# A 2-round tile of a sparse graph attention layer: its second search and its half block moved to the end of the groups

**Profile.** One profiled execution on the slowest core, in us unless ns is written; L12 is line 12 of the kernel. 1 busy time (PEld: TensorE's weight loads), 2 busy tenths in 40 slices (PEclk: granted clock), 3 DMA queues, 4 the chain that ended last, 5 costly groups with the idle time before them and its releaser, 6 DMA issues.

```text
span 174.4 us, 2554 instructions; the slowest of 8 cores (168.2 to 174.4 us)
## 1 busy us (share of the span) xinstructions
PE 130.5 (75%) x681; PEld 80.6 (46%) x681; DVE 111.6 (64%) x332; ACT 58.6 (34%) x104; POOL 51.7 (30%) x59
## 2 busy tenths in 40 slices
PE   0000199995908999679899956899899999999940
PEld 0000199942403344145378421755444744999940
DVE  0198966698493989998791988956356253121681
ACT  0025972971007362391810216301322313322100
POOL 0000580177712616530082575307170000000000
PEclk9999999999985899999999999999999999996995
DMA  3997999931118801110010085104120000000001
GB/s 108 227 295 269 327 360 237 315 136 55 51 32 241 333 12 45 36 39 4 2 42 20 3 284 198 45 0 47 15 49 15 0 2 2 4 0 4 17 21 26
DMA packets 4484, 17.08 MB, mean 98 GB/s; under 512 B 1024, under 2 KB 1952, under 8 KB 3824
## 3 DMA queue, kind: packets, MB, share of 16 engines
q1 hardware_dynamic: 2880, 12.19, 22.5%
q0 software_dynamic: 1584, 4.66, 9.9%
HBM read 14.67 MB, written 2.18 MB: 97 GB/s over the span
## 4 chain that ended last, share of the span: by engine, by line
PE 44%; DVE 20%; DMA 13%; DVEq 8%; issue 7%; POOL 2%; SPq 2%; another core or an unknown queue 1%; ACT 1%; ACTq 0%; POOLq 0%
PE ps_x L650 13%; DMA weights<-weights_in 10%; DVE cand_val L956 6%; PE ps_sum L691 5%; DVE top_idx L977 4%; PE ps_scoreT L662 3%; DMA h_edge<-h_table,edge_col 3%; PE ps_scoreT L656 3%; DVEq L978 3%; DVE relu_z L1028 3%; PE ps_misc L720 2%; PE ps_x L731 2%; PE ps_scoreT L824 2%; PE ps_score L674 2%; POOL h_edge L435 2%
## 5 line engine op out<-in xcount | busy, mean ns | idle before, releaser
L435 POOL DMA_INDIRECT h_edge<-h_table,edge_col x44 | 43.2, 983 | 54.7 <-PE ps_x L650 18.9
L650 PE MATMUL ps_x<-hT,weights 128*128 128x512 f32 x88 | 45.8, 638 | 7.2 <-DVE relu_z L1028 6.4
L1028 DVE TENSOR_TENSOR relu_z<-ps_x,neg_x1T 128x512 f32<-128x512 f32 x44 | 29.5, 687 | 21.2 <-PE ps_x L650 19.6
L650 PEld LDWEIGHTS ps_x<-hT,weights 128*128 128x128 f32 x88 | 15.8, 200 | 20.7 <-issue 20.7
L824 PE MATMUL ps_scoreT<-weights 128*128 128x1 f32 x16 | 3.5, 352 | 21.2 <-DMA weights<-weights_in 21.2
L496 ACT ACTIVATE scoreT<-ps_scoreT 128x512 f32<-128x512 f32 x11 | 6.6, 597 | 38.0 <-PE ps_scoreT L662 34.2
L977 DVE FIND_INDEX8 top_idx<-best,adj 128x8 uint32<-128x3328 f32 (+1 forms) x6 | 17.1, 2848 | 0.0
L956 DVE MAX8 cand_val<-adj 128x8 f32<-128x416 f32 (+2 forms) x35 | 14.1, 477 | 0.9 <-issue 0.9
L824 PEld LDWEIGHTS ps_scoreT<-weights 128*128 128x128 f32 x16 | 3.5, 331 | 21.2 <-issue 21.2
L691 PE MATMUL ps_sum<-prob_ring,h_edge 128*128 128x64 f32 (+1 forms) x88 | 11.5, 274 | 0.7 <-DVE prob_ring L1051 0.6
L691 PEld LDWEIGHTS ps_sum<-prob_ring,h_edge 128*128 128x128 f32 x88 | 10.7, 191 | 2.7 <-issue 2.7
(11 more groups left out here) (173 smaller groups left out, 175.4 us busy)
## 6 DMA issues: line engine op xcount, KB each, us to landing
adj<-adj_in SPq DMA_DIRECT2D x3, 1664.0 KB, 11.1
h_table<-h_all SPq DMA_DIRECT2D x2, 576.0 KB, 6.0
weights<-weights_in SPq DMA_DIRECT2D x1, 1026.0 KB, 16.8
x_all<-x_in SPq DMA_DIRECT2D x1, 832.0 KB, 7.1
const<-const_in SPq DMA_DIRECT2D x1, 710.0 KB, 12.8
h_edge<-h_table,edge_col POOLq DMA_INDIRECT x44
x_all<-x_in SPq DMA_DIRECT2D x1, 576.0 KB, 9.8
last_weights<-last_in SPq DMA_DIRECT2D x1, 576.0 KB
```

What stands on the lines that cost most here:

```text
L435: pool.indirect_dma_start(h_edge[b][:, c, :], None, h_table, bass.IndirectOffsetOnAxis(ap=edge_col[b][:, c:c + 1], axis=0)).then_inc(s_gat ...
L650: T.matmul(ps_x2[s % XR][:], w2[:, h * D:(h + 1) * D], hT[g % 2][:], start=True, stop=True).then_inc(s_x2, 1)
L1028: V.tensor_tensor(relu_z[s % ZB][:].rearrange("p (u s) -> p u s", s=slot), ps_x2[s % XR][:].rearrange("p (u s) -> p u s", s=slot), units[: ...
```

**Starting point.**

| what | value |
|---|---|
| time, median of 3 (lowest to highest) | 180.77 us (176.82 to 181.15) |
| profiled execution: its time, span of its slowest core | 175.99 us, 174.4 us |
| busy over the span: PE, DVE, ACT, POOL | 130.5, 111.6, 58.6, 51.7 us |
| chain that ended last, by engine | PE 44%, DVE 20%, DMA 13%, DVE's queue 8% |
| PE in 52 to 57 us, after 4.69 us idle | granted clock 0.50 |
| PE in 115 to 154 us | busy 37.8 of 39 us, granted clock 1.00 |
| the tail, 161 to 174.4 us | PE 6.85, DVE 7.52, ACT 1.35 us busy |

**Task.**

```python
h = maximum(layernorm(x), 0)                       # x: [3327, 128]
for each of 4 heads:                               # w1, w2, Wlin: [128, 128], a: [128]
    x1, x2 = h @ w1, h @ w2
    s = leaky_relu(x1[:, None, :] + x2[None, :, :], 0.01) @ a
    s = exp(tanh(s / 8) * 8) * adj                 # adj: [3327, 3327], sparse, denser in the first rows
    out = leaky_relu((s / s.sum(-1)) @ h @ Wlin.T, 0.01)
return x + concat(heads) @ w
```

**Patch.** The second block of T_MID (block 3, half a block) is searched at g = 7 and becomes the last group; the second half of T_B, last before, goes to g = 8 and shares a batch with the first. The maxima of T_B move from g = 2 to g = 1, the searches of blocks 4 and 5 one and two groups forward, and the overflow flags of all tiles are made at g = 3. The tail takes its tiles in the order T_A, T_B, T_MID, T_HEAVY, and the sums of the last group have a tile of their own that is multiplied with Wlin separately. Buffers, sums of weights and waits follow the new order (not shown).

```diff
@@ -69,19 +69,21 @@
 HALF = [(T_HEAVY, 1), (T_MID, 1)]
 NBLK = len(BLOCKS)
 HALVES = [1 if block in HALF or block[0] == OV else 2 for block in BLOCKS]
-GROUPS = [(0, 0), (0, 1), (1, 0), (2, 0), (2, 1), (3, 0), (4, 0), (4, 1), (5, 0), (6, 0), (5, 1)]
+GROUPS = [(0, 0), (0, 1), (1, 0), (2, 0), (2, 1), (4, 0), (4, 1), (5, 0), (5, 1), (6, 0), (3, 0)]
 NG = len(GROUPS)
 OV_ROWS_AT = 7
-BATCHES = [(0, 1), (2,), (3, 4), (5,), (6, 7), (8,), (9,), (10,)]
+BATCHES = [(0, 1), (2,), (3, 4), (5, 6), (7, 8), (9,), (10,)]
 NBAT = len(BATCHES)
 KEEP_BUSY = 6
-RUNS = [(T_HEAVY, (0, 1), 0, CH), (T_MID, (2, 3), 0, CH), (T_A, (4,), 0, CH), (T_B, (5,), 0, GC), (OV, (6,), 0, OV_CH),
-        (T_B, (7,), GC, CH)]
-RUN_B0, RUN_OV, RUN_LAST = 3, 4, 5
-SEQ = (T_MID, T_A, T_B, T_HEAVY)
-DEN = {T_HEAVY: 0, T_MID: 1, T_A: 2, OV: 3, T_B: 4}
+RUNS = [(T_HEAVY, (0, 1), 0, CH), (T_MID, (2,), 0, CH), (T_A, (3,), 0, CH), (T_B, (4,), 0, CH), (OV, (5,), 0, OV_CH),
+        (T_MID, (6,), 0, GC)]
+RUN_B, RUN_OV, RUN_LAST = 3, 4, 5
+SEQ = (T_A, T_B, T_MID, T_HEAVY)
+DEN = {T_HEAVY: 0, T_MID: 1, T_A: 2, T_B: 3, OV: 4}
+DEN_LAST = 5
+SPREADS = (0, 1, 2, 4, 5, 6, 3)
 PARTS = 8 // OV_SLOT
 OV_SOURCES = [(t, r, z) for t in range(4) for r in range(1, ROUNDS[t]) if r >= BASE[t] or (t, r) in HALF
...
@@ -278,7 +280,7 @@
         ps_den = ps_x2[2]
-        ps_lin = {T_MID: ps_x2[0], T_A: ps_hT, T_B: ps_scoreT, T_HEAVY: ps_x2[1]}
+        ps_lin = {T_MID: ps_scoreT, T_A: ps_hT, T_B: ps_x2[0], T_HEAVY: ps_x2[1]}
         ps_y = [ps_sum] + [ps_lin[t] for t in SEQ[:-1]]
...
@@ -342,11 +344,11 @@
                       d_pT_ps, d_pT, d_agg, d_mean, d_lin, d_slope, d_leaky, d_y_ps, d_y, d_out)
-        MISC = ["perm0", "perm1", "perm2", "perm3", "perm4", "ov_pos", "ov_rec", "perm5", "ov_hT", "perm6", "ov_x1",
-                "ov_lin1", "ov_edge_lin1", "bad", "den_first", "den_ov", "den_rows", "den_b1", "den_last"]
+        MISC = ["perm0", "perm1", "perm2", "perm4", "perm5", "ov_pos", "ov_rec", "ov_hT", "perm6", "ov_x1", "ov_lin1", "perm3",
+                "ov_edge_lin1", "bad", "den_first", "den_ov", "den_rows", "den_m1", "den_last"]
         PIECES = ((17, XT), (0, 9), (9, 17))
-        PERM_AT = {1: 3, 3: 4, 5: 5, 6: 6}
-        EDGES_AT = {0: 2, 2: 3, 4: 4, 6: 5, 7: 6}
+        PERM_AT = {2: 4, 3: 5, 6: 6, 7: 3}
+        EDGES_AT = {0: 2, 3: 4, 4: 5, 7: 6, 8: 3}
         STEPS = NG * H
         def misc_no(use):
...
             def gather(g):
                 b, half = GROUPS[g]
-                pool.wait_ge(s_idx, b + 1)
+                pool.wait_ge(s_idx, SPREADS.index(b) + 1)
                 if g > 1:
                     pool.wait_ge(s_x2, H * (g - 2) + 1)
...
@@ -801,13 +805,19 @@
                 pe.wait_ge(s_evac, run + 1)
                 if t == T_HEAVY:
                     pe.wait_ge(s_heavy, 1)
-                if t in (T_MID, T_HEAVY):
+                if t in (T_B, T_HEAVY):
                     pe.wait_ge(s_relu, STEPS)
                 for h in range(H):
                     T.matmul(ps_lin[t][:, h * OUT_N[t]:(h + 1) * OUT_N[t]], wlinT[:, h * D:(h + 1) * D],
                              row_sum[:, h, OUT_AT[t]:OUT_AT[t] + OUT_N[t]], start=(h == 0), stop=False,
                              skip_group_check=True)
+
+            def last_times_wlin():
+                pe.wait_ge(s_evac, RUN_LAST + 1)
+                for h in range(H):
+                    T.matmul(ps_lin[T_MID][:, h * P:h * P + HU], wlinT[:, h * D:(h + 1) * D], last_sum[:, h, :], start=False,
+                             stop=False, skip_group_check=True)
             def times_w(k):
                 t = SEQ[k]
...
                 if g == 9:
                     check_found()
                 if g == 10:
-                    chunk_weight_sums("den_first", ((0, 0, CH), (1, 0, GC), (2, 0, CH), (3, 0, GC), (4, 0, CH), (5, 0, GC)))
+                    chunk_weight_sums("den_first", ((0, 0, CH), (1, 0, GC), (2, 0, CH), (4, 0, CH), (5, 0, CH)))
                 linear2(g)
                 if g == 4:
                     overflow_records()
...
@@ -892,19 +902,20 @@
             chunk_weight_sums("den_ov", ((6, 0, OV_CH),))
             transpose_scores(NG - 1)
             times_wlin(T_A, 2)
-            times_wlin(T_MID, 1)
+            times_wlin(T_B, RUN_B)
             overflow_wlin()
-            weight_sums("den_rows", (T_HEAVY, T_MID, T_A, OV), 2)
+            weight_sums("den_rows", (*range(DEN[OV]), DEN[OV]), 2)
             aggregate(NBAT - 1, 0)
             weight_sums_of_rows()
+            times_wlin(T_MID, 1)
             times_wlin(T_HEAVY, 0)
+            add_overflow(T_A)
+            add_overflow(T_B)
+            chunk_weight_sums("den_m1", ((3, 0, GC),))
+            last_times_wlin()
+            times_w(0)
             add_overflow(T_MID)
-            add_overflow(T_A)
-            chunk_weight_sums("den_b1", ((5, GC, CH),))
-            times_wlin(T_B, RUN_LAST)
-            times_w(0)
-            add_overflow(T_B)
-            weight_sums("den_last", (T_B,), 3)
+            weight_sums("den_last", (DEN_LAST,), 3)
             times_w(1)
             add_overflow(T_HEAVY)
             times_w(2)
...
             def spread(b):
                 t, r = BLOCKS[b]
-                if b >= 2:
-                    dve.wait_ge(s_misc, misc_no(f"perm{b - 2}") + 1)
+                k = SPREADS.index(b)
+                if k >= 2:
+                    dve.wait_ge(s_misc, misc_no(f"perm{SPREADS[k - 2]}") + 1)
                 mask, _, _, _, upc, slot = of_units(t)
                 values = rec_ov if t == OV else best[t][:, r, :]
                 for to, of_unit in ((spread_val, values[:, 0:slot]), (spread_col, top_col[b][:, 0:slot])):
-                    last = V.tensor_tensor(to[b % 2][:].rearrange("p (u s) -> p u s", s=slot),
+                    last = V.tensor_tensor(to[k % 2][:].rearrange("p (u s) -> p u s", s=slot),
                                            of_unit[:, None, :].to_broadcast((P, upc, slot)),
                                            mask.rearrange("p (u s) -> p u s", s=slot), ALU.mult)
...
@@ -1238,23 +1252,23 @@
                     edges(2)
                     maxima(T_A, 0, SEGS[T_A])
                 if g == 1:
-                    find(3)
+                    best_eights(T_A, 0, 3)
+                    maxima(T_B, 0, SEGS[T_B])
                 if g == 2:
-                    maxima(T_B, 0, SEGS[T_B])
+                    find(4)
                 if g == 3:
-                    find(4)
-                if g == 5:
                     find(5)
                 if g == 6:
                     heavy_rows()
                     overflow_columns()
                     spread(6)
                 if g == 7:
+                    find(3)
+                if g == 8:
                     count_found(T_HEAVY)
                     count_found(T_MID)
                     count_found(T_A)
                     count_found(T_B)
-                if g == 8:
                     dve.wait_ge(s_count, 4)
                     check_found()
                 relu_step(H * g + 2)
@@ -1266,15 +1280,11 @@
                     add_lin1(g - 1)
                 if g == 4:
                     overflow_hots(1)
-                if g == 1:
-                    best_eights(T_A, 0, 3)
                 if g == 2:
-                    overflow_flags(T_HEAVY)
-                    overflow_flags(T_MID)
-                    overflow_flags(T_A)
+                    best_eights(T_B, 0, 3)
                 if g == 3:
-                    best_eights(T_B, 0, 3)
-                    overflow_flags(T_B)
+                    for t in range(4):
+                        overflow_flags(t)
                     overflow_distances()
                 if g == 7:
                     overflow_lin1()
```

More of the change, by code:

```diff
@@ L236, in build_program @@
         prob_unit = [prob_ring[k % PB] for k in range(NBAT)]
-        hv_sum = sb("hv_sum", [P, H, P])
+        hv_sum, last_sum = sb("hv_sum", [P, H, P]), sb("last_sum", [P, H, HU])
         row_sum, row_den = sb("row_sum", [P, H, ROWS]), sb("row_den", [P, H, ROWS])
@@ L241, in build_program @@
         ov_unit, ov_lin = sb("ov_unit", [P, H, P]), sb("ov_lin", [P, H, D])
-        den16, den_pick = sb("den16", [OV_UPC, 5, CH * H]), sb("den_pick", [P, 5, CH, H])
-        den_unit, den_inv_row = sb("den_unit", [P, 5, H]), sb("den_inv_row", [P, 4, H])
+        den16, den_pick = sb("den16", [OV_UPC, 6, CH * H]), sb("den_pick", [P, 6, CH, H])
+        den_unit, den_inv_row = sb("den_unit", [P, 6, H]), sb("den_inv_row", [P, 4, H])
         den_more = sb("den_more", [P, H])
@@ L515, in copy_run @@
                 sums = ps_sum[:].rearrange("p (c h u) -> p h c u", c=n_chunks, h=H)[:, :, lo:hi, :]
-                if t in (T_MID, T_A, T_B):
+                if r == RUN_LAST:
+                    to = last_sum[:]
+                elif t in (T_MID, T_A, T_B):
                     to = row_sum[:, :, OUT_AT[t] + units.start:OUT_AT[t] + units.stop]
@@ L520, in copy_run, with copy_weight_sums @@
```

(52 more changed lines are left out.)

**After the run.** New time over old: 1.072, so slower.

The kernel after takes 191.37 us (median of 10 runs, 189.31 to 193.57) where the kernel before takes 179.97 us (10 runs, 176.82 to 181.94): ratio 1.072, interval 1.062 to 1.083. In some executions one die is slower than the other at a lower clock: ratios given with an interval leave these out, ratios of two medians do not (without them the early load gives 1.049, both edits 1.038 and the fillers 1.056, from one or two runs each), and the profiled executions of both edits, of the product moved ahead and of the fillers are such ones.

A forecast was written before the change was run, and what follows sets the result against it. Bound until about 109 us by VectorE's searches, then the overflow block's loads, afterwards by gapless TensorE. 2.5 + 1.0 + 0.4 + 0.9 = +4.8 us gave 181.6 (from 176.8) or 185.6 (from the median); taken 182.6 us, range 178 to 187.

The forecast's parts named there:

- All four terms of the sum: VectorE idling for the fourth tile +2.5 us, TensorE's clock +1.0, search in the eighth group +0.4, tail +0.9.
- the fourth, of the tail: Behind the last aggregation: a full-width Wlin product moves there, the half-width one replacing the last saves nothing; +0.9 us.
- this step: Before the overflow flags: VectorE reaches the fourth tile near 59.2 us and idles until about 61.7 us; +2.5 us.
- That the delay would pass whole through flags, records and gather: From overflow flags to the gather releasing TensorE at 109.26 us: VectorE's +2.5 us arrives undiminished.
- It was to end about when TensorE asks for its permutation: Eighth group: the search put there, some 4.6 us with its spread, ends about when its permutation is wanted; +0.4 us.
- The step was right in kind: At the gather: TensorE's wait grows from 1.7 to perhaps 5 us; half a chance of a clock drop, +1 us.
- The step that failed: In the tail: the sum held only +0.9 us for the Wlin products, with no term for the clock.
- The batch of weights saved: Tail: one batch fewer of tanh, exp and weights is off the path; no term in the sum.

The follow-up runs named there:

- the early load: Kernel after with the fourth adjacency tile's load started one gather sooner; 186.68 us against 178.53 us before, ratio 1.046.
- both edits: Kernel after with the fourth tile's load one gather sooner and the second tile's second search put back to g = 5; 185.33 us, ratio 1.038.
- the product moved ahead: Kernel after with the second tile's full-width Wlin product moved ahead of the last aggregation; 188.30 us, ratio 1.060 (1.018 to 1.101).
- the fillers: Kernel after with three idle 128x512 products on TensorE ahead of its wait for the eighth group's gather; 189.21 us, ratio 1.062.

**Why the prediction was wrong.**

The direction was right, if barely called (slower 0.46, within 2% 0.42). The size was not: +4.8 us and 178 to 187 us were forecast, and the kernel takes 191.4 us, 11.4 us more in the medians and 11.1 us more in the mean end of the cores. The forecast of 182.6 us also started from 177.8 us, 2.2 us below the median of the kernel before (180.0 us). All four terms of the sum came out larger than forecast; the fourth, of the tail, lacked a part: it had the moved product nearly right and put the clock of the tail at nothing.

**The main cause is that VectorE stands still for a load.** The maxima of the fourth tile were moved one group forward, to where that tile had not landed: VectorE waited 3.3 us for it on average, 0.1 to 6.3 us by core, and the stretch up to the overflow flags grew by 3.6 of the 11.1 us. With the load started one gather sooner the wait was gone, that stretch took 34.2 instead of 38.8 us, the last result came 2.7 us sooner, and the kernel took 186.7 us (178.5 before it). The prediction had this step and put it at 2.5 us, from one core: VectorE at the tile at 59.2 us, the tile usable at 61.7 us. On the slowest core the tile was usable at 61.7 us as forecast, but VectorE stood there from 57.1 us on, so it waited 4.6 us. The load is asked for by a gather's landing and VectorE arrives by its own chain, so the wait differs by core; the metric takes the slowest core. That the delay would pass whole through flags, records and gather was right: the stretch from the scan to the transposes behind the gather is 25.6 us in both kernels.

**The search placed at g = 7.** It was to end about when TensorE asks for its permutation, +0.4 us. Measured +1.7 us from the overflow's x1 product in g = 7 to the first sums of weights. The permutation does not wait for the search alone: it shares a PSUM bank with the overflow's products, and VectorE frees that bank only behind the search, two maxima of x1 + x2 and the score addition. TensorE stood 0.7 to 0.8 us at that point on seven cores and 1.4 us on one, and the permutation's own matmuls, which stood ahead of this stretch before, take another 0.4 us of it. With the search put back to g = 5 the stretch fell from 29.6 to 28.1 us (27.8 before).

**The clock behind the gather.** The step was right in kind, 1 us for half a chance of a fall. In the kernel before no core lost any clock between the transposes of g = 7 and the overflow's x1 product (7.4 us); in the kernel after TensorE was at 1.2 GHz for part of that stretch on six of eight cores, and the mean was 9.7 us, +2.3 us. The wait directly ahead of the transposes was 3.1 us on average (1.9 to 5.2 us; the prediction feared 5 us), 1.1 us before (0.1 to 2.2 us). Its length alone does not tell the cores apart: two that waited 2.9 and 3.2 us kept their clock, and the one that waited least, 1.9 us, lost most. Fillers that kept TensorE busy ahead of the wait gave 7.1 us at 2.4 GHz on five of eight cores. The search, put back to g = 5, cut the wait to 0.7 us and gave 7.2 to 8.0 us on six cores. The Trainium skill, "TensorE: Matmul & The Clock Gate", section "HAM oscillation — how this bites in real kernels", describes matmuls between waits for DMA that run slow because the wait lets the clock fall. By that rule a filled wait keeps the clock, and the trace agrees, on five of eight cores at 7.1 us; two of the others lost it at a later wait of 1.8 and 2.3 us.

**The tail.** +0.9 us was forecast for one product with Wlin at full clock, and nothing for the clock. Measured +2.8 us from the first sums of weights to the first product with w. The product was priced nearly right: with it left out the stretch behind the row sums went from 10.1 to 8.9 us, 1.1 us, though it took 1.91 us where it stood on the slowest core, as the low clock lasts nearly as long without it. The step that failed is the clock, which the sum took as unchanged in the tail: in that stretch the cores lost 2.3 us to the low clock before and 3.8 us after, and still 3.6 us with the product left out. Where a core lost the same 3.4 us, the stretch took 8.6 us before and 9.7 us after. The last 0.3 us are in the stretch ahead of the row sums. Why the clock stays down longer is open: TensorE was busy throughout, before and after, and with the product moved ahead of the last aggregation the two stretches together shrank by 0.65 us only.

Early load and search at g = 5 together gave 185.3 us (1.038): two edits, neither of which touches the new order of groups, take back 6.1 of 11.1 us (0.8 of them in the tail, by a clock that no edit explains). What is left lies mostly in the tail and in the clock behind the gather. The batch of weights saved was off the path, as the prediction had it: VectorE's and ScalarE's busy times fell by 0.8 and 0.3 us and no stretch shows it.

**What to carry to other kernels.**

Work moved forward has to be set against the landing of its data on every core, not on one, and a search moved back against every semaphore of the bank that its result goes through. A wait opened on the path can cost more than its length: VectorE waited 3.3 us, and the time that TensorE lost to the low clock up to the flags was 3.8 us, where it was 2.1 us before and 1.5 us with the load sooner. So add to the sum what the following stretch takes at half clock, and give a tail whose clock falls a term of its own for it, with a range, beside the price of the products moved.

**What the runs showed that was not expected.**

- TensorE's clock went to half in the tail of every core, before and after, within 0.3 to 3.3 us of the row sums, with TensorE never idle from there to the first product with w (11.20 us busy out of 11.20, clock 0.54, on core 2 of the kernel after). So idle time is not its only forerunner; what runs there are products of 4 to 128 columns. Which of them matters is open.
- Without the wait for the load the new order of searches costs VectorE nothing up to the flags: 33.7 to 34.2 us on seven of eight cores, where the kernel before took 33.8 to 34.5 us on five. The mean before is higher (35.2 us) by three cores on which VectorE waited longer for TensorE.
- Three useless 128x512 products (2.84 us) in idle time made the next stretch shorter by 2.5 us, from a mean of 9.7 to 7.15 us, on the cores where they held the clock.
